# A norm moved into the preparation of cross attention, and gram operands turned from fp16 rows

### What is the reference?

```python
x = x + attn(layernorm(x))               # (16, 256, 128)
x = x + xattn(layernorm(x), ctx_768)     # 16 heads of 64
x = x + ffn(layernorm(x))                # 8 experts, top 2

def delta_rule_chunkwise(q, k, v, beta): # chunks of 32 tokens, 4 heads of 32
    q, k = l2norm(q), l2norm(k)
    v, kb = v * beta, k * beta
    M = where(strict_lower, kb @ k.T, 0)
    T = solve_triangular(eye + M, eye)
    ...
    attn = where(incl_lower, q_i @ k_i.T, 0)

def layernorm(x):
    return (x - mean(x)) / sqrt(var(x) + 1e-05)
```

### Which lines change?

In `delta_solve` the turned rows come from the fp16 halves of q and k, high and low, where before the fp32 rows were turned and split afterwards; they land in PSUM as fp16, and ScalarE copies all of a unit's in one instruction. The keys of `ak` lie together (kind before head), so that one instruction writes the low halves of two tiles. TensorE turns unit i + 1 ahead of the products of unit i, and the other engines begin unit i + 3 where they began i + 2. The block of the second norm is gone: its instructions are spread over the queues of `cross_attention`'s preparation, with four buffers of normalised rows where there were two, and four banks of the score tiles for the turned ones. GpSimd's adding of the bias waits for the rows to have been normalised. In `delta_apply` the views of `ak` follow its new order and nothing else changes; that part and the removed function, which is shown above, are left out of the diff.

```diff
@@ -630,11 +532,12 @@
         minus_ident = sb("minus_ident16", [P, P], F16)
         whole = ctx.enter_context(nc.psum_tensor("dl", [P, 8 * 512], F32))
         bank = [whole[:, n * 512:n * 512 + 512] for n in range(8)]
+        halves = [bank[n].bitcast(F16) for n in range(2)]
         t_ps = whole[:, 2 * 512:].rearrange("p (t c j) -> p t c j", c=CT - 1, j=C)
 
         pe_steps = sem("dl_pe_steps")
         betas, normed, scaled, vb_hi, qk_hi = sem("dl_betas"), sem("dl_normed"), sem("dl_scaled"), sem("dl_vb_hi"), sem("dl_qk_hi")
-        turned, kqt_hi, kqt_ready, gram_ready = sem("dl_turned"), sem("dl_kqt_hi"), sem("dl_kqt_ready"), sem("dl_gram_ready")
+        lows, turned, kqt_ready, gram_ready = sem("dl_lows"), sem("dl_turned"), sem("dl_kqt_ready"), sem("dl_gram_ready")
         masked, at_hi, at_stored = sem("dl_masked"), sem("dl_at_hi"), sem("dl_at_stored")
         ng_ready, nu_turned, nu_dve, nu_act = sem("dl_ng_ready"), sem("dl_nu_turned"), sem("dl_nu_dve"), sem("dl_nu_act")
         t_clear, t_one, sub_dve, sub_pool = sem("dl_t_clear"), sem("dl_t_one"), sem("dl_sub_dve"), sem("dl_sub_pool")
@@ -667,14 +570,8 @@
                     vb[:, two, 0].rearrange("p t h w -> p t (h w)"), ALU.subtract)
                 dve.wait_ge(qk_hi, i + 1)
                 nc.vector.tensor_tensor(q16[:, two, 1, :], qkn[:, k, :, 0, :], q16[:, two, 0, :], ALU.subtract)
-                for half in range(2):
-                    nc.vector.tensor_tensor(
-                        ak[:, i * 2 + half, 1, :, DH:], qkn[:, k, half, 1, :].rearrange("p (h d) -> p h d", d=DH),
-                        ak[:, i * 2 + half, 0, :, DH:], ALU.subtract)
-                dve.wait_ge(kqt_hi, i + 1)
-                nc.vector.tensor_tensor(kqt[:, k, 1].rearrange("p t a n -> p (t a n)"), bank[k][:],
-                                        kqt[:, k, 0].rearrange("p t a n -> p (t a n)"),
-                                        ALU.subtract).then_inc(kqt_ready, 1)
+                keys = lambda a: ak[:, 2 * i:2 * i + 2, a, 1].rearrange("p t h d -> p t (h d)")
+                nc.vector.tensor_tensor(keys(1), qkn[:, k, :, 1, :], keys(0), ALU.subtract).then_inc(lows, 1)
 
             def mask(i, k):
                 two = bass.ds(i * 2, 2)
@@ -693,14 +590,17 @@
             normalise(0, 0)
             normalise(1, 1)
             low(0, 0)
+            dve.wait_ge(lows, 1)
+            normalise(2, 0)
+            low(1, 1)
             for i in range(B + 1):
-                if i + 2 < B:
-                    dve.wait_ge(kqt_ready, i + 1)
-                    normalise(i + 2, i % 2)
                 if i >= 1:
                     mask(i - 1, (i - 1) % 2)
-                if i + 1 < B:
-                    low(i + 1, (i + 1) % 2)
+                if i + 3 < B:
+                    dve.wait_ge(lows, i + 2)
+                    normalise(i + 3, (i + 3) % 2)
+                if i + 2 < B:
+                    low(i + 2, i % 2)
 
             for m in range(C // 4):
                 if m % 2 == 0:
@@ -749,14 +649,15 @@
             def attn_low(i, k):
                 pool.wait_ge(at_hi, i + 1)
                 nc.gpsimd.tensor_tensor(
-                    ak[:, bass.ds(i * 2, 2), 1, :, 0:C], at[:, k].rearrange("p (t h) n -> p t h n", t=2),
-                    ak[:, bass.ds(i * 2, 2), 0, :, 0:C], ALU.subtract).then_inc(at_stored, 1)
+                    ak[:, bass.ds(i * 2, 2), 1, 0], at[:, k].rearrange("p (t h) n -> p t h n", t=2),
+                    ak[:, bass.ds(i * 2, 2), 0, 0], ALU.subtract).then_inc(at_stored, 1)
 
             scale(0, 0)
             scale(1, 1)
+            scale(2, 0)
             for i in range(B + 1):
-                if i + 2 < B:
-                    scale(i + 2, i % 2)
+                if i + 3 < B:
+                    scale(i + 3, (i + 3) % 2)
                 if i >= 1:
                     attn_low(i - 1, (i - 1) % 2)
             pool.wait_ge(nu_turned, C // 4)
@@ -779,25 +680,31 @@
                                      kv[:, k].rearrange("p (t h) w -> p t (h w)", t=2),
                                      ACT.Copy).then_inc(vb_hi, 1)
                 nc.scalar.activation(q16[:, two, 0, :], qkn[:, k, :, 0, :], ACT.Copy)
-                nc.scalar.activation(ak[:, two, 0, :, DH:],
+                nc.scalar.activation(ak[:, two, 0, 1],
                                      qkn[:, k, :, 1, :].rearrange("p t (h d) -> p t h d", d=DH),
                                      ACT.Copy).then_inc(qk_hi, 1)
+
+            def take_turned(i, k):
                 act.wait_ge(turned, i + 1)
-                nc.scalar.activation(kqt[:, k, 0].rearrange("p t a n -> p (t a n)"), bank[k][:],
-                                     ACT.Copy).then_inc(kqt_hi, 1)
+                nc.scalar.activation(kqt[:, k].rearrange("p s t a n -> p (s t a n)"), halves[k][:],
+                                     ACT.Copy).then_inc(kqt_ready, 1)
 
             def attn_high(i, k):
                 act.wait_ge(masked, i + 1)
-                nc.scalar.activation(ak[:, bass.ds(i * 2, 2), 0, :, 0:C],
+                nc.scalar.activation(ak[:, bass.ds(i * 2, 2), 0, 0],
                                      at[:, k].rearrange("p (t h) n -> p t h n", t=2), ACT.Copy).then_inc(at_hi, 1)
 
             high(0, 0)
             high(1, 1)
+            take_turned(0, 0)
+            high(2, 0)
             for i in range(B + 1):
                 if i >= 1:
                     attn_high(i - 1, (i - 1) % 2)
-                if i + 2 < B:
-                    high(i + 2, i % 2)
+                if i + 1 < B:
+                    take_turned(i + 1, (i + 1) % 2)
+                if i + 3 < B:
+                    high(i + 3, (i + 3) % 2)
             for m in range(C // 4):
                 if m % 2 == 1:
                     act.wait_ge(nu_turned, m + 1)
@@ -815,15 +722,20 @@
             step = Chain(pe, pe_steps)
 
             def turn(i, k):
-                pe.wait_ge(normed, i + 1)
-                for half in range(2):
-                    for a in range(2):
-                        n = (half * 2 + a) * P
-                        last = nc.tensor.transpose(bank[k][:, n:n + P], qkn[:, k, half, a, :], g.ident[:])
+                pe.wait_ge(lows, i + 1)
+                for s in range(2):
+                    for half in range(2):
+                        rows = (q16[:, i * 2 + half, s, :],
+                                ak[:, i * 2 + half, s, 1].rearrange("p h d -> p (h d)"))
+                        for a in range(2):
+                            n = ((s * 2 + half) * 2 + a) * P
+                            last = nc.tensor.transpose(halves[k][:, n:n + P], rows[a], g.ident16[:])
                 last.then_inc(turned, 1)
 
             def grams(i, k):
                 wait_apart(pe, kqt_ready, i + 1, g.passed)
+                if i >= 2:
+                    wait_apart(pe, masked, i - 1, g.passed)
                 for h in range(H):
                     rows = slice(DH * h, DH * h + DH)
                     for half in range(2):
@@ -841,11 +753,10 @@
                 last.then_inc(gram_ready, 1)
 
             turn(0, 0)
-            turn(1, 1)
             for i in range(B):
+                if i + 1 < B:
+                    turn(i + 1, (i + 1) % 2)
                 grams(i, i % 2)
-                if i + 2 < B:
-                    turn(i + 2, i % 2)
             pe.wait_ge(masked, B)
             for m in range(C // 4):
                 for s in range(4):
@@ -890,7 +801,7 @@
 
         tt = sb("tt", [P, TILES, 2, H * C], F16)
         vb = sb("vb", [P, TILES, 2, H, 2 * DH], F16)
-        ak = sb("ak", [P, TILES, 2, H, 2 * DH], F16)
+        ak = sb("ak", [P, TILES, 2, 2, H, DH], F16)
         q16 = g.delta[:].bitcast(F16).rearrange("p t (a n) -> p t a n", a=2)
         delta_solve(nc, g, tt, vb, ak, q16)
         delta_apply(nc, g, tt, vb, ak, q16)
...
@@ -1845,6 +1756,19 @@
         p_ready, pt_ready, pt_hi, pt_lo = sem("xa_p_ready"), sem("xa_pt_ready"), sem("xa_pt_hi"), sem("xa_pt_lo")
         pv_ready, added = sem("xa_pv_ready"), sem("xa_added")
         rows_summed, rows_known = sem("xa_rows_summed"), sem("xa_rows_known")
+        GROUP = 4
+        GROUPS = TILES // GROUP
+        ROWS = 4
+        rstd = sb("ln2_rstd", [P, TILES], F32)
+        shift = sb("ln2_shift", [P, TILES], F32)
+        xn = sb("ln2_xn", [P, ROWS, GROUP, D], F32)
+        ln_steps, var_ready, root_ready = sem("ln2_steps"), sem("ln2_var_ready"), sem("ln2_root_ready")
+        scales_ready, ln_turned = sem("ln2_scales_ready"), sem("ln2_turned")
+        normed = (sem("ln2_normed_even"), sem("ln2_normed_odd"))
+        xt_high, xt_low = sem("ln2_xt_high"), sem("ln2_xt_low")
+        group_bank = lambda i: score[i % 4 // 2][:, i % 2 * 512:i % 2 * 512 + 512]
+        of_group = lambda x, i: x[:, 2 * i:2 * i + 2, PAD:PAD + L]
+        by_batch = lambda bank: bank.rearrange("p (b l) -> p b l", l=L)
         block = ctx.enter_context(nc.Block())
 
```

(84 more changed lines are left out.)

### Where does the old version spend its time?

One profiled execution on the slowest core, in us unless ns is written; L12 is line 12 of the kernel. 1 busy time (PEld: TensorE's weight loads), 2 busy tenths in 40 slices (PEclk: granted clock), 3 DMA queues, 4 the chain that ended last, 5 costly groups with the idle time before them and its releaser, 6 DMA issues. The chain is left out here.

```text
span 1200.3 us, 27886 instructions
## 1 busy us (share of the span) xinstructions
PE 853.4 (71%) x10682; PEld 612.2 (51%) x10682; DVE 820.6 (68%) x1830; ACT 598.3 (50%) x1115; POOL 385.1 (32%) x428
## 2 busy tenths in 40 slices
PE   3895774467738899758533679999985539888890
PEld 2553553246634466446422546656655537666660
DVE  6445988969988444736997458888885475555555
ACT  4565541167768343268623455565644315444443
POOL 0134657310010122400000313233233266777771
PEclk9997556569965899878866689999996559999995
DMA  7110000012300566220000300000000101111118
GB/s 222 53 59 36 3 3 1 0 40 65 115 2 3 180 227 229 78 78 2 1 1 1 141 1 1 1 1 1 2 1 20 53 13 44 52 52 53 50 52 217
DMA packets 60757, 64.56 MB, mean 54 GB/s; under 512 B 7321, under 2 KB 54449, under 8 KB 60129
## 3 DMA queue, kind: packets, MB, share of 16 engines
q1 hardware_dynamic: 56096, 53.59, 14.3%
q0 software_dynamic: 4544, 9.32, 2.8%
HBM read 43.36 MB, written 13.24 MB: 47 GB/s over the span
## 5 line engine op out<-in xcount | busy, mean ns | idle before, releaser
L1894 POOL TENSOR_TENSOR xes<-xes,xrs 128x1024 f32<-128x1024 f32 x32 | 60.9, 1902 | 173.1 <-DVE xrs L1973 173.1
L2316 ACT ACTIVATE fh<-ff 128x512 f32<-128x512 f32 x71 | 42.4, 598 | 104.5 <-PE ff L80 103.4
L2278 POOL DMA_INDIRECT ff_y<-fys,fto_row x71 | 75.0, 1056 | 26.6 <-issue 16.8
L2265 POOL DMA_INDIRECT fxg<-ff_rows,ffrom_row x71 | 69.4, 977 | 25.7 <-issue 20.1
L2467 DVE COPY fys<-ff 128x128 f32<-128x128 f32 x71 | 20.7, 291 | 71.5 <-PE ff L2558 71.5
L78 PE MATMUL ff<-fxb,expert_w 128*128 128x128 f16 x284 | 65.4, 230 | 0.0
L80 PE MATMUL ff<-fxb,expert_w 128*128 128x128 f16 x284 | 65.3, 230 | 0.1
L2542 PE MATMUL ff<-fone_hot,fb1h 128*128 x284 | 63.8, 225 | 1.3
L79 PE MATMUL ff<-fxb,expert_w 128*128 128x128 f16 x284 | 63.2, 222 | 0.0
L78 PE MATMUL xscore<-xvw,xpt 128*128 128x128 f16 x256 | 47.3, 227 | 14.0 <-DVE xpt L1986 14.0
L1986 DVE TENSOR_TENSOR xpt<-xturned,xpt 128x1024 f16<-128x1024 f32 x32 | 39.2, 1224 | 25.7 <-ACT xpt L1919 25.7
(11 more groups left out here) (500 smaller groups left out, 3535.5 us busy)
## 6 DMA issues: line engine op xcount, KB each, us to landing
toep<-fir_rows SPq DMA_DIRECT2D x32, 646.0 KB, 4.0
expert_halves<-expert_half SPq DMA_DIRECT2D x8, 512.0 KB, 2.6
wide_ak<-ak SPq DMA_DIRECT2D x64, 64.0 KB, 2.4
expert_w<-expert_halves SPq DMA_DIRECT2D x4, 1024.0 KB, 7.8
arena<-ff_y SPq DMA_DIRECT2D x8, 512.0 KB, 7.2
x_tok<-in_x SPq DMA_DIRECT2D x4, 512.0 KB, 4.9
expert_raw<-in_L_ffn_w SPq DMA_DIRECT2D x4, 512.0 KB, 7.0
expert_raw<-in_L_ffn_w SPq DMA_DIRECT2D x8, 256.0 KB, 6.9
```

The lines of the kernel that those rows point to most:

```text
L1894: nc.gpsimd.tensor_tensor(heads(es, i), heads(es, i), rs[:, i % DEEP].unsqueeze(2).to_broadcast([P, XH, SKV]), ALU.mult).then_inc(p_ready, 1)
L2265: nc.gpsimd.indirect_dma_start(xg[:, b % XBUF], None, rows_store.ap(), bass.IndirectOffsetOnAxis(from_row[:, b:b + 1], axis=0)).then_inc(g ...
L2278: nc.gpsimd.indirect_dma_start(y_store.ap(), bass.IndirectOffsetOnAxis(to_row[:, b:b + 1], axis=0), ys[:, b % YBUF], None).then_inc(scatte ...
L2316: nc.scalar.activation(h32[:, b % 2].rearrange("p c n -> p (c n)"), ph[b % HBUF][:], ACT.Gelu, scale=1 / WS).then_inc(gelu_ready, 1)
```

### What were the times without the change?

| what | value |
|---|---|
| time, median of 3 runs | 1198.79 us (1197.11 to 1199.02) |
| the profiled execution: its time, its span | 1202.09 us, 1200.3 us |
| PE busy | 853.4 us (71%) |
| DVE busy | 820.6 us (68%) |
| ACT busy | 598.3 us (50%) |
| POOL busy | 385.1 us (32%) |
| 108 to 180 us (gram stage): PE, DVE, ACT, POOL busy | 51.95, 66.02, 35.18, 42.10 us of 72 |
| the same stretch: granted clock of TensorE | 0.50 |
| 640 to 682 us (second norm, preparation): PE, DVE, ACT, POOL busy | 23.28, 28.87, 19.77, 9.94 us of 42 |
| the same stretch: granted clock of TensorE | 0.58 |

### What was predicted before the run?

VectorE, then TensorE at 3.6 us a unit, bounds the gram stage (about 5.5 us saved); norm and preparation ran in series (about 11.5 us saved by merging). 1198.8 - 17 = 1181.8 us; predicted 1182, range 1174 to 1190.

### Faster or slower?

The edit saved 1.1% of the run time.

The changed kernel takes 1186.03 us (median of 4 runs, 1183.32 to 1186.45), the kernel before 1197.95 us (4 runs). The ratio is 0.9888, with a 95% interval of 0.9867 to 0.9909: 13.4 us faster (10.9 to 15.9). The profiled execution took 1183.32 us, with a span of 1181.6 us.

What follows compares the result with a forecast made beforehand.

Steps and rivals of the forecast that it cites:

- VectorE set the pace of the gram stage, and TensorE sets it after: Delta rule's gram stage: VectorE's 4.21 us a unit fall near 3.0 us, leaving TensorE to set 3.6 us.
- the gram stage gains 5.5 us: Delta rule's gram stage: 64.5 us from first gram to last shortens, saving about 5.5 us despite a 2.3 us later start.
- the sum: Gram stage after its first gram: 16 units of 3.6 us less 0.85 us, 56.8 us.
- VectorE has to lose both the subtraction of the turned rows and one of the key subtractions: Gram stage: dropping the 0.68 us subtraction and merging 1.16 us of key subtractions into about 0.55 us leaves VectorE near 3.0 us.
- the merged norm brings the keys 11.5 us earlier: Second norm and cross attention's preparation: merged, the last transposes end near 31 us, prepared keys start about 11.5 us earlier.
- the length before: Second norm, then cross attention's preparation, in the kernel before: about 637.1 to 680.0 us, 42.9 us in series.
- the gain there is the overlap with the statistics: Merged second norm: TensorE's turns and ScalarE's high halves of the weights hide under 8.5 us of statistics.
- the way to a slower kernel: Gram chain at 4.8 us a unit costs 10 us, merged norm's queues lose its gain: 1209 us; chance of slower 0.03.

### Why was the prediction right, and where its terms were off?

Forecast were 1182 us and 17 us of gain; measured were 1186.03 us and 13.4 us (ratio 0.9888, 0.9867 to 0.9909). The main cause is the second norm with the preparation of cross attention: from the first statistics to the first prepared keys it takes 34.10 us where it took 43.55 us, 9.45 of the 13.4 us, and with that part of the change alone the stretch was 34.11 us and the kernel 8.3 us faster (5.0 to 11.5). The gram stage gave 3.94 us (78.06 to 74.12 us), and with its part alone the kernel was 3.1 us faster (0.8 to 5.3).

- **That VectorE set the pace of the gram stage, and TensorE sets it after: right.** A unit fell from 4.21 to 3.56 us (forecast 3.6 us), and VectorE, gapless before, now waits 0.32 us in each for the products (so it needs 3.24 us, forecast near 3.0 us).
- **That the gram stage gains 5.5 us: too much by 1.6 us against the second trace of the kernel before, by 0.8 us against the slowest of five traces with the old gram stage (78.06 to 78.78 us).** Counted from the first normalisation, the first product came 2.83 us later, not 2.3 us. From there to the last product there were 57.1 us, near the 56.8 us of the sum, but by luck: two units took 0.8 and 1.05 us longer than the others, as TensorE stood idle in them (0.51 and 0.77 us), which the sum had left out, and the sum counted one turning of a unit too many. The rest, from the last mask on, took 8.10 us; with the old gram stage it took 7.57 to 8.14 us, so that is spread.
- **That VectorE has to lose both the subtraction of the turned rows and one of the key subtractions: the first was not needed.** The forecast subtracted both from VectorE and came to TensorE's 3.6 us a unit. With nothing but the new order of the keys, and so one subtraction of 0.61 us in place of two of 1.16 us, a unit took 3.67 us and the gram stage 71.63 us, 2.5 us less than with the whole change. The removed subtraction was VectorE's work, but TensorE's products and turning, 3.6 us, were right below. Turning from fp16 halves adds a wait at the start, for both halves. Its shorter units also left no slack for TensorE's own gaps: with the gram part alone four units of 3.87 to 4.75 us stand among ten of 3.56 to 3.60 us. In all eight traces each such gap of more than 0.25 us ends 1.24 to 1.60 us after a load of 16384 bytes on the instruction queue, so they are, by the traces, waits for code. Whether the fp16 turning or the further unit under way costs the 2.5 us was not tried apart.
- **That the merged norm brings the keys 11.5 us earlier: 11.6 us against the trace that the forecast was made from, 9.45 us against a second one.** The step that failed is the length before. One trace showed 45.7 us, but a second trace of the same kernel and two kernels with the same norm took 43.5 to 43.6 us. In the first trace one VectorE instruction, the output weights' low half, took 2.88 us where the second has 1.21 us: GpSimd added the bias at the same time, and in the second trace that took longer instead, 3.96 us for 2.34 us, off the path. VectorE's two last waits for ScalarE were 0.5 us longer in all as well. (TensorE's clock rose later too, and the last eight weight transposes took 1.68 us for 1.16 us, but the next product started at the same time in both.) These 2.1 us and the gram stage's 1.6 us are the 3.6 us by which the gain was missed, to within rounding.
- **That the gain there is the overlap with the statistics: half of it.** Depth and merging were told apart by all four combinations: 43.55 us in its own block with two buffers, 38.52 us in its own block with four, 39.03 us merged with two, 34.10 us merged with four. Four row buffers and banks bring 4.9 to 5.0 us, merging 4.4 to 4.5 us, and they add up. The forecast spoke of the second alone. Three of the four have their loops unrolled and the first has not; unrolling alone was not tried. By one trace, part of what the buffers bring is TensorE's clock: in the own block with four of them the weights behind the norm were turned at the upper clock, in 3.26 us of busy time for 5.46 us.
- **That the longer chain of normalising, scaling, splitting and turning might run at 4.8 us a unit, and the merged queues wait for each other (the way to a slower kernel): it did not come.** A unit took 3.56 us, and VectorE, which has the most work in the merged stage, was busy for 30.94 of its 34.10 us.

### What carries over to other kernels?

Before several edits are put in at once to relieve an engine, see how far below it the next one lies: here one instruction saved 0.54 us of a 4.21 us unit and the next engine stood at 3.6 us, so all further relief could bring 0.1 us a unit and had costs of its own. A chain of small steps over four engines can gain as much by buffers (here 5.0 us) as by other work that fills its waits (4.5 us); try the two apart. And take a stage's length from two traces before a sum of a few microseconds is built on it.

### What did the runs show of the hardware?

A VectorE instruction's time depended much on GpSimd. In the kernel before, the two key subtractions took 0.48 us together in the first unit, while GpSimd had nothing, and 1.16 us in later units, while it scaled and subtracted; the one instruction that replaced them took 0.41 us alone and 0.62 us beside GpSimd. In the changed kernel four normalisations took 1.10 us, but 2.09 us where the first of them met the adding of the bias: it took 1.32 us and ended 0.08 us after the adding, and the three behind it took 0.33 to 0.34 us each again (rows of VectorE and GpSimd):

```profile
657.01 1.10 DVE L1899 TENSOR_SCALAR ln_xn<-x_tok,mean_var,ln_rstd 128x128 f32<-128x128 f32 x4
...
659.37 2.09 DVE L1899 TENSOR_SCALAR ln_xn<-x_tok,mean_var,ln_rstd 128x128 f32<-128x128 f32 x4
```

```profile
658.25 2.36 POOL L1815 TENSOR_TENSOR x_tok<-x_tok,arena 128x1024 f32<-128x1024 f32 x1 [5.33 <-DVE ln_xn L1899]
```

The Trainium skill, "SBUF — State Buffer", section "Who interferes with whom", says that a VectorE instruction with two SBUF inputs, or one in a two-port mode, which `tensor_scalar` can enter, contends with a GpSimd instruction that reads SBUF, and that the one issued first holds the shared ports for its whole length. The traces agree that they contend: 0.48 against 1.16 us for the subtractions, 1.10 against 2.09 us for the normalisations. Who holds the ports did not always go by the profile's starts: the low half of the output weights, with two inputs in SBUF, started some 0.55 us after GpSimd's adding of the bias in two traces of the same kernel, and took 2.88 us in one and 1.21 us in the other, where the adding took 3.96 us for 2.34 us; where the two differ, the measurement counts. By the contention the merged key subtraction gained since it can be made to wait once in place of twice, which no run here separated from its being one instruction.

TensorE's clock in the turning of the weights was not set by that code alone: the same transposes got 0.58 (mostly the lower level, 1.2 GHz) after the norm with two buffers in its own block, in which TensorE made four or eight transposes at a time with waits of 0.3 to 1.3 us between, and 1.00 (2.4 GHz) after the norm with four, in which sixteen followed each other and then twice eight, with waits of 1.3 and 0.5 us. That gave 2.2 us of TensorE's busy time.
